# The low-part term of a feed-forward product, issued one piece later

**Profile.** The page is one execution under the profiler, slowest core; times in us unless marked ns, Lnnn a source line. Parts: engine busy times, 40 slices in busy tenths (PEclk is TensorE's granted clock), DMA queues, the critical chain, the costliest instruction groups (busy, mean ns, idle before and its releaser), DMA issues.

```text
span 2531.0 us, 46220 instructions
## 1 busy us (share of the span) xinstructions
PE 2217.2 (88%) x15812; PEld 1910.0 (75%) x15812; DVE 1941.7 (77%) x5006; ACT 1464.1 (58%) x3653; POOL 1085.4 (43%) x1196
## 2 busy tenths in 40 slices
PE   4998898998999889898998899899898998999755
PEld 3987787877788777787877778787787877778533
DVE  5868777887768887787877877778876887868764
ACT  3654675745557474664746557484664746556343
POOL 3555443454434544344443544435543454434400
PEclk9999999999999999998999989999999999999866
DMA  4100000111001010010101100010000111001011
GB/s 122 51 16 22 28 31 1 50 30 41 19 22 34 27 39 18 31 47 7 39 18 45 34 21 22 18 49 30 30 30 12 38 32 39 18 18 39 5 51 34
DMA packets 65189, 79.29 MB, mean 31 GB/s; under 512 B 9877, under 2 KB 55461, under 8 KB 64936
## 3 DMA queue, kind: packets, MB, share of 16 engines
q1 hardware_dynamic: 56768, 73.68, 9.3%
q10 hardware_dynamic: 8168, 2.41, 0.4%
HBM read 67.43 MB, written 8.65 MB: 30 GB/s over the span
## 4 chain that ended last, share of the span: by engine, by line
PE 44%; DVE 28%; ACT 14%; issue 7%; POOL 4%; DMA 1%; ACTq 1%; DVEq 0%; POOLq 0%
PE ps L1361 9%; PE ps L1387 9%; ACT u L863 7%; PE ps L1185 6%; PE ps L1190 4%; DVE st L916 3%; PE ps L1301 3%; DVE u L1007 3%; PE ps L1342 3%; PE ps L1273 2%; POOL rstd L675 2%; DVE u L1088 2%; DVE xc L952 2%; PE ps L1207 2%; DVE nmxT L1094 2%
## 5 line engine op out<-in xcount | busy, mean ns | idle before, releaser
L720 POOL TENSOR_TENSOR gl<-gf,gh 128x512 fp32r<-128x512 f32 x384 | 519.8, 1354 | 791.1 <-DVE gh L1175 790.9
L891 ACT ACTIVATE gf<-ps,b1T 128x256 f32<-128x256 f32 x768 | 322.9, 475 | 133.5 <-PE ps L1361 128.6
L1175 DVE CAST gh<-gf 128x512 fp32r<-128x512 f32 x384 | 171.0, 445 | 263.4 <-ACT gf L891 262.7
L1361 PE MATMUL ps<-hTh,W1h 128*128 128x256 f32 x1536 | 353.8, 312 | 12.0 <-issue 12.0
L1361 PE MATMUL ps<-hTh,W1l 128*128 128x256 f32 x1536 | 312.2, 285 | 0.0
L1361 PE MATMUL ps<-hTl,W1h 128*128 128x256 f32 x1536 | 311.6, 285 | 0.0
L1387 PE MATMUL ps<-W2h,gh 128*128 128x256 f32 x1536 | 284.9, 308 | 25.4 <-DVE gh L1175 25.4
L1361 PEld LDWEIGHTS ps<-hTh,W1h 128*128 128x128 f32 x1536 | 249.4, 195 | 59.9 <-issue 51.6
L1387 PE MATMUL ps<-W2h,gl 128*128 128x256 f32 x1536 | 256.6, 290 | 16.6 <-POOL gl L720 16.4
L673 POOL TENSOR_TENSOR ve<-mv,epsG 128x2 f32<-128x2 f32 (+1 forms) x269 | 83.7, 311 | 404.5 <-DVE mv L922 404.5
L1387 PEld LDWEIGHTS ps<-W2h,gh 128*128 128x128 f32 x1536 | 213.9, 194 | 50.0 <-DVE gh L1175 29.1
(11 more groups left out here) (210 smaller groups left out, 4829.1 us busy)
## 6 DMA issues: line engine op xcount, KB each, us to landing
u<-target_rows SPq DMA_DIRECT2D x60, 512.0 KB, 3.9
xc<-in_x_dram SPq DMA_DIRECT2D x32, 256.0 KB, 3.7
xt<-in_x_dram SPq DMA_DIRECT2D x16, 512.0 KB, 4.5
out_dram<-V SPq DMA_DIRECT2D x15, 512.0 KB, 3.3
u<-in_L_gnn_W_dram SPq DMA_DIRECT2D x12, 512.0 KB, 4.0
adjM<-in_adj_dram SPq DMA_DIRECT2D x32, 128.0 KB, 2.1
adjT<-in_adj_dram SPq DMA_DIRECT2D x15, 256.0 KB, 3.7
xc<-target_rows SPq DMA_DIRECT2D x4, 512.0 KB, 4.1
```

The source lines that it names most:

```text
L720: pool.tensor_tensor(gl[:, (FP * o + p) % NS, :], gf[:, (FP * o + p) % NG, :], gh[:, (FP * o + p) % NS, :].bitcast(F32), ALU.subtract).the ...
L891: i = act.activation(gf[:, (FP * o + p) % NG, c * CM:(c + 1) * CM], ps[:, FF1 + p % 2, c * CM:(c + 1) * CM], ACT.Gelu, bias=b1T[:, l, 2 * ...
L1175: dve.tensor_copy(gh[:, (FP * o + p) % NS, :], gf[:, (FP * o + p) % NG, :]).then_inc(gh_ready.sem, 1)
L1361: ins = pe.matmul(ps[:, FF1 + p % 2, c % 2 * CM:(c % 2 + 1) * CM], w[:, l, k, c * P:(c + 1) * P], v[s][:, k, :], start=(i == 0 and k == 0) ...
```

**Starting point.**

| what | value |
|---|---|
| time, median of 3 runs | 2541.92 us (2526.71 to 2550.34) |
| span of the profiled execution | 2531.0 us |
| TensorE products, busy | 2217.2 us, 88% |
| VectorE, busy | 1941.7 us, 77% |
| ScalarE, busy | 1464.1 us, 58% |
| GpSimd, busy | 1085.4 us, 43% |
| GpSimd subtraction for `gl`, mean of 384 | 1354 ns |
| TensorE's share of the chain that ended last | 44% |
| VectorE's share of that chain | 28% |

**Task.**

```python
for l in range(3):
    scores = leaky_relu(si[:, :, None] + sj[:, None, :] + attn_b[l], 0.2)
    attn = softmax(where(mask, scores, -inf))
    h = layernorm(x + attn @ x, g1[l], beta1[l])
    ff = gelu(h @ W1[l] + b1[l]) @ W2[l] + b2[l]     # 256 -> 1024 -> 256
    x = layernorm(h + ff, g2[l], beta2[l])
```

**Change tried.** The products of a piece with the low part move out of `ff2` into `ff2_low`, which is called behind the next piece's products with the high part. The last piece's low part gets a step of its own, 45, and its high part moves from step 44 to 43. The increment of `g_used`, by which VectorE may overwrite the slot of `gh` and read the finished sum, moves with the low part.

```diff
--- before.py
+++ after.py
@@ -41,7 +41,8 @@
 GELU_AT = (3, 11, 22, 34)
 GH_AT = (5, 15, 23, 36)
 GL_AT = (7, 16, 30, 39)
-FF2_AT = (12, 22, 33, 44)
+FF2_AT = (12, 22, 33, 43)
+FF2_LAST_AT = 45
 
 M_N2, M_N2_RS, M_XN, M_XB, M_X1 = 9, 14, 14, 19, 19
 M_LN0, M_LN0_RS, M_Z0, M_MASK = 12, 12, 16, 25
@@ -1366,7 +1367,6 @@
             def ff2(it, o, p):
                 n, l, s, r = Seg(it, SL, o), o // NSTR % L, o % NSTR, (FP * o + p) % NS
                 y = [ps[:, FF2 + o % 2, g * D:(g + 1) * D] for g in range(GM)]
-                ins = None
                 if p == 0:
                     if exists(it, o - 2):
                         pe.wait_ge(*xn_ready(Seg(it, SL, o - 2), 1))
@@ -1378,14 +1378,24 @@
                         for k in range(KC):
                             pe.matmul(y[g][:, k * P:(k + 1) * P], hT[s][:, k, g * P:(g + 1) * P],
                                       identf[:, :], start=False, stop=False, skip_group_check=True)
-                for i, (w, v) in enumerate(((W2h, gh), (W2l, gh), (W2h, gl))):
-                    if i != 1:
-                        pe.wait_ge(*(gh_ready if i == 0 else gl_ready)(n, p + 1))
+                pe.wait_ge(*gh_ready(n, p + 1))
+                for w in (W2h, W2l):
                     for c in (2 * p, 2 * p + 1):
                         for g in range(GM):
                             m = c % 2 * CM + g * P
-                            ins = pe.matmul(y[g], v[:, r, m:m + P], w[:, l, c, :], start=False,
-                                            stop=(c == FC - 1 and i == 2), skip_group_check=True)
+                            pe.matmul(y[g], gh[:, r, m:m + P], w[:, l, c, :], start=False, stop=False,
+                                      skip_group_check=True)
+                if p >= 1:
+                    ff2_low(it, o, p - 1)
+
+            def ff2_low(it, o, p):
+                n, l, r = Seg(it, SL, o), o // NSTR % L, (FP * o + p) % NS
+                pe.wait_ge(*gl_ready(n, p + 1))
+                for c in (2 * p, 2 * p + 1):
+                    for g in range(GM):
+                        m = c % 2 * CM + g * P
+                        ins = pe.matmul(ps[:, FF2 + o % 2, g * D:(g + 1) * D], gl[:, r, m:m + P], W2h[:, l, c, :],
+                                        start=False, stop=(c == FC - 1), skip_group_check=True)
                 ins.then_inc(g_used.sem, 1)
 
             def ff(h, it, o):
@@ -1393,6 +1403,8 @@
                     ff1(it, o, FF1_AT.index(h))
                 if h in FF2_AT:
                     ff2(it, o, FF2_AT.index(h))
+                if h == FF2_LAST_AT:
+                    ff2_low(it, o, FP - 1)
 
             def init(h, o):
                 if (o, h) == (0, 0):
```

**Estimate beforehand.** TensorE, busy 88% of the span, was taken to set the pace. Half of its 16.4 us of low-part stops, 8 us, came off the kernel before, with nothing added for delayed scores: 2533 us, range 2510 to 2552.

**Effect.** Change in run time: +0.42%.

The changed kernel takes 2552.06 us (median of 17 runs, 2538.64 to 2559.09), the kernel before 2541.84 us in the runs beside them: a ratio of 1.0042, 95% interval 1.0028 to 1.0056. It is slower by 0.4%, some 10 us, and lies just above the forecast range, which ended at 2552. The profiled execution has a span of 2540.5 us.

The account below looks back on a forecast made before the run.

Parts of the forecast that it names:

- the strongest way to a longer time: Last piece's high terms ahead of the tail's scores: about 1.5 us in each of 16 tails, 24 us less 8, 2558 us.
- The gain from the deferral: TensorE's second product: the low part should be ready when wanted, ending most of 16.4 us in 36 stops; 8 us counted.
- The half: Share of TensorE's 16.4 us of low-part stops counted as gain, since earlier arrival at the next wait returns part: 8 us, 0.3%.
- The later release of buffers: High tile's slot freed one piece later, the second product's end one step later: should cost little; VectorE waited only 1.0 us there.

**Why the prediction was wrong.**

**The main cause of the slower time is that the tail's score products, which form the attention scores of the first of the later layers, come 1.5 us later.** With the last piece's high part at step 43 and no longer at 44, twelve feed-forward products (eight of the last piece, four of the piece before) are issued ahead of the score products of the tail, and TensorE works through them in that order. The Trainium skill, "TensorE: Matmul & The Clock Gate", section "Step-by-step: what each phase is for", says that matmuls stay in program order and only weight loads are pulled ahead; the trace agrees, the scores start at 1019.26 us, behind those twelve products, which start at 1017.40 us. ScalarE's wait for the scores rose from 14.8 to 37.5 us in 15 tails, and VectorE's wait for ScalarE's copy of them from 8.9 to 31.7 us. With only this move made in the kernel before, the time was 2552.17 us, a ratio of 1.0052, and ScalarE's wait 37.6 us. With this move alone taken back from the changed kernel, it was 2526.6 us, 0.9955, and the wait 14.8 us again. In the program the move overtakes nothing but these score products. In the profiled executions ScalarE's copy of them stands on the chain that ended last in 2 of 16 tails before, in all 16 with the change and with the move alone, and in 7 with the deferral alone.

**The step that failed.** The prediction named this as the strongest way to a longer time: if VectorE wanted the scores at once, twelve products, about 1.5 us, would delay each of 16 tails, 24 us in all. It then left this term out of the sum and gave no reason for that. It rested on TensorE's own waits and timeline, while in the waits of the engines that read the scores the "if" was already met. Before the change ScalarE, which reads them first, waited for the scores in 15 tails of 15 and VectorE for ScalarE's copy in 15 of 15, so neither engine had slack at this place, and the 1.5 us of the twelve products were passed on. 15 x 1.5 is 22.5 us, beside 22.7 us measured in ScalarE's wait. The term that stood at nothing measured 13 us of time with the move alone (ratio 1.0052) and 22 us behind the deferral (1.0042 over 0.9955). So 2552 us were measured in place of 2533 us (2541.92 less 8 is nearer 2534), just outside a range that ended at 2552 and on the other side of the kernel before.

**The gain from the deferral was right in kind and about right in size.** All 36 stops for the low part, 16.4 us, disappeared, and the prediction counted half as gain, 8 us. With the deferral alone the kernel was faster by 0.45% (0.24% to 0.67%), 11 us of 2539.78. The half was a guess: what became of the stops was a longer wait for `z`, the normalised input of a tail layer (71.9 us before, 98.3 us with the deferral alone), and no run shows why 11 us were left.

**Whether the two parts add up is not shown.** By the ratios they don't quite: 1.0052 times 0.9955 is 1.0007, and the whole change measured 1.0042 (1.0028 to 1.0056); behind the move the deferral gains next to nothing (2552.17 us without it, 2552.06 with it). The runs list a mean granted clock each, and it differs between kernels. Among the runs with 0.945 to 0.950 the medians are 2535.1 us before (9 runs), 2554.2 us with the last piece moved alone (6), 2527.1 us with the deferral alone (8) and 2549.0 us with both (8). There the move costs 19 us without the deferral and 22 us with it, and the deferral gains 8 us without the move and 5 us with it, so the parts come close to adding up. But the band was chosen after the runs, and why the clock differs is open.

**The later release of buffers cost nothing that matters.** VectorE never waited for TensorE before it wrote the high part, neither before nor after: all its waits there (262.7 us before, 264.8 after) ended with ScalarE's GELU. Its wait for the end of the second product's sum rose from 1.0 to 3.8 us, in 6 stops both times. It rose likewise, to 3.9 us, with the deferral alone, in a kernel faster than before.

**What to carry to other kernels.**

Before work is moved ahead of something on an engine that issues in order, look up who reads what is overtaken, in the waits of the reading engine. In this kernel a reader that already waited, in 15 tails of 15, waited 1.5 us longer in each, and the time rose by 13 to 22 us. And when a change shifts several things, even by one step, each shift is priced by itself: here a gain of 11 us, measured alone, hid under that cost.

**What the runs showed of the hardware that was not expected.**

**One stop cost more than its idle time.** TensorE's timeline before, around one stop for the low part (start us, us, instruction, idle before it):

```profile
988.96 0.63 PE L1387 MATMUL ps<-W2l,gh 128*128 128x256 f32 x4
989.98 0.75 PE L1387 MATMUL ps<-W2h,gl 128*128 128x256 f32 x4 [0.39 <-POOL gl L720]
```

The second row starts 1.02 us behind the first; without a stop the same two rows start 0.47 us apart (1017.99 and 1018.46 us in the changed kernel's timeline). The stop delayed the start by 0.55 us, with 0.39 us listed as idle. The four products of the first row are listed with 0.63 us, yet without a stop the next row starts 0.47 us behind them: products overlap, and the overlap of 0.16 us is lost at the stop. The Trainium skill, "Perfetto Trace Analysis", section "Identifying the Most-Contended Engine", says that TensorE's matmul busy share isn't a good measure of how near it is to its peak, because pipelined instructions look smaller in the trace. The overlap here agrees that they are pipelined; that they look smaller, these rows don't show, as 0.63 us is longer than the spacing of 0.47 us.

**The granted clock fell during a wait for `z`, and stayed low for different lengths.** The stretches around the first tail layer's `z` (its normalised input) at one place, before and then after the change (us from and to, length; TensorE's busy us and instructions, then those of weight loads, VectorE, ScalarE and GpSimd; granted clock; DMA share; GB/s):

```profile
993.00:996.00 3.00, 0.44 (x4) 0.20 (x2) 1.60 (x9) 0.00 (x0) 1.21 (x2) 0.93 0.00 0
996.00:999.00 3.00, 2.82 (x13) 2.83 (x14) 2.97 (x7) 1.41 (x3) 2.40 (x1) 0.50 0.00 0
999.00:1002.00 3.00, 3.00 (x18) 2.00 (x17) 2.90 (x5) 1.12 (x4) 0.00 (x0) 1.00 0.02 5
```

```profile
1000.00:1003.00 3.00, 0.00 (x0) 0.00 (x0) 1.56 (x10) 0.00 (x0) 1.21 (x2) 0.90 0.00 0
1003.00:1006.00 3.00, 2.61 (x12) 2.61 (x13) 2.97 (x8) 1.20 (x3) 2.25 (x1) 0.50 0.00 0
1006.00:1009.00 3.00, 3.00 (x14) 2.73 (x12) 2.90 (x4) 1.22 (x3) 0.16 (x1) 0.50 0.02 5
```

TensorE stood still for 2.74 us in the one, up to 996.18 us, and for 3.41 us in the other, up to 1003.39 us. In both the clock fell before the stop was over: the first stretch of each has a mean of 0.93 or 0.90. Behind the stop TensorE ran at half its clock, the level of 1.2 GHz, for one stretch of 3 us before the change and for two after it; in the stretch from 1009 us on it was back at 0.96. Single runs of one kernel differ by more than the change moves the median, and the clock goes with it: the 25 runs of the kernel before beside the experiments go from 2525.5 us at a mean granted clock of 0.952 to 2549.9 us at 0.937. Whether the clock is the cause of that, and why the mean clock differs between the kernels, was not settled.
